# Softmax of landmark queries over all keys: two pairs of heads per step, 512 keys at a time, with a maximum per chunk

## The diff under test

The unit of work becomes a chunk of 512 keys for two pairs of heads (two of the 32-partition row tiles): 32 units in place of 16 rounds of twice the size. Scores are double-buffered, each chunk has a maximum of its own, the partial products with the values are kept per chunk, and when the four chunks of two pairs are done they are weighted by the exponential of the difference of their maxima and added. VectorE empties one of the eight banks of turned blocks that four units fill. The staging copies on GpSimd go. The router's ranking is spread in halves over more units, and its last five operations move into the `inverse` stage.

The lines taken out are those of the functions of the same names above; they are left out here.

```diff
...
+def kernel3(nc, qbd, KT, V1, tbd, e_bias, comb, rank, picked, GR, TOPG, TOPK, T, M, NPR, ctx):
...
+    CW, KTS = 512, 4
+    NC = T // CW
+    NPP, NU = NPR // 2, NPR // 2 * NC
...
+    e3 = sb("t_e3", [P, 2, 2, CW])
+    e3t = sb("t_e3t", [P, 2, 2, KTS, P])
+    nmx = sb("t_nmx", [P, NPP, 2, NC])
+    sums = sb("t_sums", [P, NPP, 2, NC])
+    low, tot = (sb(f"t_{n}", [P, 2, 2]) for n in ("low", "tot"))
+    wt = sb("t_wt", [P, 2, 2, NC])
+    ttb = sb("t_ttb", [P, NC, P])
+    scaled = sb("t_scaled", [P, 2, NC, P // 2])
+    both_heads = sb("t_both", [P, 2, 32])
+    p3 = ps("t_p3", [P, 2, 2, CW])
+    pt = ps("t_pt", [P, 2, KTS, P])
+    pu = ps("t_pu", [P, NC, P])
+    pw = ps("t_pw", [P, NC, P])
...
+    where = lambda u: (u // NC, u % NC, u % 2)
+    on_act = lambda u: 1 if u % NC == 1 else 2
+    act_copies = lambda u: sum(on_act(v) for v in range(u + 1))
+    dve_copies = lambda u: sum(2 - on_act(v) for v in range(u + 1))
...
+            def scores(u):
+                pp, c, s = where(u)
+                wait(pe, ex_ok, 2 * (u - 1))
+                for q in range(2):
+                    n = 2 * pp + q
+                    rows = slice(32 * (n % 4), 32 * (n % 4) + 32)
+                    mm = nc.tensor.matmul(p3[:, s, q, :], qbd[rows, n, :], KT[rows, n // 4, c * CW:(c + 1) * CW],
+                                          start=True, stop=True, tile_position=(rows.start, 0))
+                mm.then_inc(s_ok, 1)
+            def turn(u):
+                pp, c, s = where(u)
+                pe.wait_ge(ex_ok, 2 * u + 2)
+                for q in range(2):
+                    if u:
+                        if q < on_act(u - 1):
+                            pe.wait_ge(ta_ok, act_copies(u - 1) - (on_act(u - 1) - 1 - q))
+                        else:
+                            pe.wait_ge(tv_ok, dve_copies(u - 1))
+                    for t in range(KTS):
+                        mm = nc.tensor.transpose(pt[:, q, t, :], e3[:, s, q, t * P:(t + 1) * P], ident[:])
                     mm.then_inc(tr_ok, 1)
...
+            def values(u):
+                pp, c, s = where(u)
+                pe.wait_ge(ta_ok, act_copies(u))
+                wait(pe, tv_ok, dve_copies(u))
+                if c == 0:
+                    wait(pe, uc_ok, pp)
+                for t in range(KTS):
+                    for q in range(2):
+                        g = 2 * q + t % 2
+                        mm = nc.tensor.matmul(pu[32 * g:32 * g + 32, c, :], V1[:, 2 * pp + q, c * KTS + t, :], e3t[:, s, q, t, :],
+                                              start=(t < 2), stop=(t >= 2), tile_position=(0, 32 * g))
                 mm.then_inc(u_ok, 1)
...
+            def gather(pp):
+                pe.wait_ge(uc_ok, pp + 1)
+                wait(pe, sc_ok, pp)
+                for c in range(NC):
+                    mm = nc.tensor.transpose(pw[:, c, :], ttb[:, c, :], ident[:])
+                mm.then_inc(w_ok, 1)
+            for u in range(NU + 4):
+                if u < NU:
+                    scores(u)
+                if 0 <= u - 1 < NU:
+                    turn(u - 1)
+                if 0 <= u - 2 < NU:
+                    values(u - 2)
+                if u >= 4 and (u - 4) % NC == NC - 1:
+                    gather((u - 4) // NC)
...
+            def exp(u):
+                pp, c, s = where(u)
+                for q in range(2):
+                    act.wait_ge(mx_ok, 2 * u + q + 1)
+                    if q == 0:
+                        wait(act, tr_ok, 2 * (u - 1))
+                    nc.scalar.activation(e3[:, s, q, :], p3[:, s, q, :], ACT.Exp, bias=nmx[:, pp, q, c:c + 1],
+                                         accum_out=sums[:, pp, q, c:c + 1]).then_inc(ex_ok, 1)
+            def take_turned(u):
+                pp, c, s = where(u)
+                for q in range(on_act(u)):
+                    act.wait_ge(tr_ok, 2 * u + q + 1)
+                    if q == 0:
+                        wait(act, u_ok, u - 1)
+                    nc.scalar.copy(e3t[:, s, q], pt[:, q]).then_inc(ta_ok, 1)
+            def weigh(pp):
+                act.wait_ge(d_ok, pp + 1)
+                nc.scalar.activation(wt[:, pp % 2], wt[:, pp % 2], ACT.Exp).then_inc(we_ok, 1)
+            for u in range(NU + 4):
+                if u < NU:
+                    exp(u)
+                if 0 <= u - 1 < NU:
+                    take_turned(u - 1)
+                if u >= 2 and (u - 2) % NC == NC - 1 and u - 2 < NU:
+                    weigh((u - 2) // NC)
...
+            def route(u):
+                if u == 1:
                     group_scores()
...
+                elif u == 3:
                     choose_groups()
...
+                elif 5 <= u < 5 + E:
+                    count(sc[:], E, [(u - 5) // 2 * 2], [u % 2 == 1])
+                elif u == 5 + E:
+                    chosen(E, TOPK)
+                    lanes.join(0)
+                    nc.vector.tensor_copy(picked[:], rank[:, 1]).then_inc(picked_ok, 1)
+                    both(tt, comb[:], comb[:], rank[:, 1], ALU.mult)
+                    lanes.join(0)
+                    dve.wait_ge(picked_ok, 1)
+            def maximum(u):
+                pp, c, s = where(u)
+                dve.wait_ge(s_ok, u + 1)
+                for q in range(2):
+                    nc.vector.tensor_reduce(nmx[:, pp, q, c:c + 1], p3[:, s, q, :], AX.X, ALU.max, negate=True).then_inc(mx_ok, 1)
+            def take_turned(u):
+                pp, c, s = where(u)
+                for q in range(on_act(u), 2):
+                    dve.wait_ge(tr_ok, 2 * u + q + 1)
+                    wait(dve, u_ok, u - 1)
+                    nc.vector.tensor_copy(e3t[:, s, q], pt[:, q]).then_inc(tv_ok, 1)
+            def compare(pp):
+                z = pp % 2
+                dve.wait_ge(mx_ok, 2 * NC * (pp + 1))
+                step(nc.vector.tensor_reduce(low[:, z], nmx[:, pp], AX.X, ALU.min))
+                wait(dve, sc_ok, pp - 1)
+                tt(wt[:, z], over(low[:, z], NC), nmx[:, pp], ALU.subtract).then_inc(d_ok, 1)
+            def take_values(pp):
+                dve.wait_ge(u_ok, NC * (pp + 1))
+                wait(dve, w_ok, pp)
                 nc.vector.tensor_copy(ttb[:], pu[:]).then_inc(uc_ok, 1)
...
+            def divide(pp):
+                z = pp % 2
+                dve.wait_ge(we_ok, pp + 1)
+                dve.wait_ge(ex_ok, 2 * NC * (pp + 1))
+                step(tt(sums[:, pp], sums[:, pp], wt[:, z], ALU.mult))
+                step(nc.vector.tensor_reduce(tot[:, z], sums[:, pp], AX.X, ALU.add))
+                step(nc.vector.reciprocal(tot[:, z], tot[:, z]))
+                step(tt(wt[:, z], wt[:, z], over(tot[:, z], NC), ALU.mult))
+                dve.wait_ge(w_ok, pp + 1)
+                tt(scaled[:], pw[:].rearrange("p c (q x) -> p q c x", q=2), wt[:, z].unsqueeze(3).to_broadcast([P, 2, NC, P // 2]),
+                   ALU.mult).then_inc(sc_ok, 1)
+                dve.wait_ge(sc_ok, pp + 1)
+                step(nc.vector.tensor_reduce(both_heads[:], scaled[:].rearrange("p q c (r e) -> p q e (c r)", r=2), AX.X, ALU.add))
+                step(tt(tbd[:, 2 * pp:2 * pp + 2, :].rearrange("p q (h d) -> p q h d", h=2),
+                        both_heads[:].rearrange("p q (h d) -> p q h d", h=2),
+                        bmask[:].unsqueeze(1).unsqueeze(3).to_broadcast([P, 2, 2, 16]), ALU.mult))
+            for u in range(NU + 5):
+                if u < NU:
+                    maximum(u)
+                if 0 <= u - 1 < NU:
+                    take_turned(u - 1)
+                if u >= 2 and (u - 2) % NC == NC - 1 and u - 2 < NU:
+                    compare((u - 2) // NC)
+                if u >= 3 and (u - 3) % NC == NC - 1 and u - 3 < NU:
+                    take_values((u - 3) // NC)
+                if u >= 5 and (u - 5) % NC == NC - 1:
+                    divide((u - 5) // NC)
+                route(u)
...
             def find_shares():
+                both(nc.vector.tensor_reduce, s1[:], comb[:], AX.X, ALU.add)
+                both(ts, s1[:], s1[:], 1e-20, None, ALU.add)
+                both(nc.vector.reciprocal, s1[:], s1[:])
+                both(ts, s1[:], s1[:], SCALE, None, ALU.mult)
+                both(tt, comb[:], comb[:], over(s1[:], E), ALU.mult)
                 for k in range(TOPK):
                     of_choice(share[:, k], comb[:], k)
```

More of the change, by code:

```diff
@@ L1388, in _ @@
             step(tt(Vb[:], pt[:], over(cm[:], P), ALU.mult))
-def kernel3(nc, qbd, KT, V1, tbd, e_bias, comb, rank, picked, GR, TOPG, TOPK, SCALE, T, M, NPR, ctx):
+def kernel3(nc, qbd, KT, V1, tbd, e_bias, comb, rank, picked, GR, TOPG, TOPK, T, M, NPR, ctx):
     sb = lambda name, shape, dt=F32: ctx.enter_context(nc.sbuf_tensor(name, shape, dt))
@@ L1395, in kernel3 @@
     sem = lambda name: nc.alloc_semaphore(name=name)
-    NT = T // P
-    HT = T // 2
+    CW, KTS = 512, 4
+    NC = T // CW
+    NPP, NU = NPR // 2, NPR // 2 * NC
     ident = sb("t_ident", [P, P])
```

(54 more changed lines are left out.)

## The program it belongs to

```python
Q_l = Q.reshape(b, H, M, n // M, HD).mean(axis=-2)   # M = 64 landmarks
K_l = K.reshape(b, H, M, n // M, HD).mean(axis=-2)
kernel1 = softmax(einsum('bhnd,bhmd->bhnm', Q, K_l))
kernel2 = softmax(einsum('bhmd,bhkd->bhmk', Q_l, K_l))
kernel3 = softmax(einsum('bhmd,bhnd->bhmn', Q_l, K))  # 64 rows, 2048 keys
SV = (kernel1 @ iterative_inv(kernel2)) @ (kernel3 @ V)
```

## Baseline

| | us |
|---|---|
| median of 3 | 2596.93 |
| profiled execution, time | 2602.73 |
| profiled execution, span | 2600.8 |
| PE busy, whole span | 2001.7 |
| DVE busy, whole span | 1640.8 |
| 1657 to 1665: granted PE clock | 0.79 |
| 1665 to 1677: granted PE clock; PE busy, DVE busy of 12 us | 1.00; 9.01, 8.82 |
| 1720 to 1790: granted PE clock; PE, DVE, ACT busy of 70 us | 0.95; 57.74, 43.55, 34.91 |
| first score product of the stage starts | 1649.9 |
| last write of the stage's result starts | 1794.99 |

### One profiled run, no edit

One profiled execution on the slowest core, in us unless ns is written; L12 is line 12 of the kernel. 1 busy time (PEld: TensorE's weight loads), 2 busy tenths in 40 slices (PEclk: granted clock), 3 DMA queues, 4 the chain that ended last, 5 costly groups with the idle time before them and its releaser, 6 DMA issues. The chain is left out here.

```text
span 2600.8 us, 34292 instructions
## 1 busy us (share of the span) xinstructions
PE 2001.7 (77%) x11807; PEld 1096.9 (42%) x11807; DVE 1640.8 (63%) x3948; ACT 983.4 (38%) x1830; POOL 486.7 (19%) x554
## 2 busy tenths in 40 slices
PE   0029997899999999999996188686308989899986
PEld 0016651233333333333331055354208956688843
DVE  8964438787878778787820994574004389444446
ACT  1113320266666666666675022253002345322200
POOL 1210003000000000000000420111760067466610
PEclk9999995699999999999998589798558989999988
DMA  2036656602020201202001641001220053455565
GB/s 79 33 124 210 206 182 225 216 1 75 1 74 1 75 25 51 75 1 75 1 10 58 205 147 68 1 1 65 107 99 1 1 185 99 128 168 167 185 250 186
DMA packets 170570, 251.13 MB, mean 97 GB/s; under 512 B 18946, under 2 KB 140674, under 8 KB 168738
## 3 DMA queue, kind: packets, MB, share of 16 engines
q1 hardware_dynamic: 137666, 171.20, 20.9%
q0 software_dynamic: 20064, 65.16, 6.8%
q10 hardware_dynamic: 12672, 12.58, 1.4%
HBM read 124.49 MB, written 124.01 MB: 96 GB/s over the span
## 5 line engine op out<-in xcount | busy, mean ns | idle before, releaser
L942 ACT ACTIVATE c_prob<-c_pst 128x512 f32<-128x512 f32 (+1 forms) x1152 | 585.9, 577 | 431.5 <-PE c_pst L897 225.1
L971 DVE TENSOR_REDUCE c_mx<-c_pf 128x1 f32<-128x512 f32 x768 | 498.8, 684 | 45.0 <-PE c_pf L872 43.2
L872 PE MATMUL c_pf<-c_ka,c_qa 97*128 97x512 bf16 (+3 forms) x1280 | 444.1, 375 | 59.6 <-DVE c_mx L971 25.2
L897 PE MATMUL c_pst<-c_qa,c_ka 100*128 100x512 bf16 (+3 forms) x1280 | 418.8, 352 | 15.2 <-ACT c_prob L942 5.4
L913 PE MATMUL c_po<-c_prob,c_vh 128*32 128x512 f32 (+3 forms) x2560 | 290.1, 539 | 0.0
L968 DVE CUSTOM_DVE_ANT_0 c_spare<-c_pf,c_cut 128x128 f32<-128x128 f32 (+3 forms) x512 | 240.7, 483 | 67.0 <-PE c_pf L872 66.4
L872 PEld LDWEIGHTS c_pf<-c_ka,c_qa 97*128 97x128 bf16 x1280 | 124.0, 98 | 305.4 <-DVE c_mx L971 166.1
L897 PEld LDWEIGHTS c_pst<-c_qa,c_ka 100*128 100x128 bf16 x1280 | 123.6, 98 | 285.5 <-ACT c_prob L942 208.0
L857 POOL DMA_DIRECT2D s_att<-c_att x8 | 4.3, 537 | 928.6 <-DVE c_att L1005 928.6
L1646 POOL DMA_INDIRECT s_parts<-x_yr,x_tags x144 | 139.5, 969 | 87.6 <-DVE x_yr L2316 64.2
L1852 DVE SCALAR_TENSOR_TENSOR i_X<-i_pm,i_eyes 128x512 f32<-128x512 f32 x48 | 32.6, 690 | 176.1 <-PE i_pm L1755 175.8
(11 more groups left out here) (339 smaller groups left out, 3219.5 us busy)
## 6 DMA issues: line engine op xcount, KB each, us to landing
s_slots<-c_zero POOLq DMA_DIRECT2D x6, 3264.0 KB, 12.6
x_xr<-s_slots SPq DMA_DIRECT2D x72, 272.0 KB
x_rows<-s_parts SPq DMA_DIRECT2D x8, 2048.0 KB, 8.7
c_qa<-s_qs SPq DMA_DIRECT2D x32, 384.0 KB
c_ka<-s_ks SPq DMA_DIRECT2D x32, 384.0 KB
s_vs<-b_va SPq DMA_DIRECT2D x32, 256.0 KB, 3.5
c_vh<-s_vs SPq DMA_DIRECT2D x8, 1024.0 KB, 13.8
s_qs<-b_parts SPq DMA_DIRECT2D x16, 384.0 KB, 3.1
```

What stands on the lines that cost most here:

```text
L872: nc.tensor.matmul(pf[:, i % NF, 0:kn], qa[0:R0, s, hh, qt * P:(qt + 1) * P], ka[0:R0, s, hh, k0:k0 + kn], start=True, stop=True).then_inc ...
L897: mm = nc.tensor.matmul(pst[:, u % NS, at:at + qn], ka[0:R1, s, hh, kt * P:(kt + 1) * P], qa[0:R1, s, hh, qb * QB + q0:qb * QB + q0 + qn], ...
L942: nc.scalar.activation(prob[:, g % NP, hh, 0:w], pst[:, u % NS, 0:w], ACT.Exp).then_inc(exp_ok, 1)
L971: nc.vector.tensor_reduce(mx[:, fh, qt, part:part + 1], pf[:, a % NF, 0:kn], AX.X, ALU.max).then_inc(max_ok, 1)
```

## Expected

No engine was full; one TensorE order through ScalarE and back bound the kernel, with VectorE the limit at first after the change. Start 12 plus 9, ranking 62.6, then 4.5, 28 and drain 7 gave 123 to 124 us; program 2577, range 2563 to 2592.

## On the chip

The kernel needs nearly the same time, 0.49% more.

The program became slower: 2611.62 us (median of nine runs, 2605.89 to 2616.15) against 2597.64 us of the kernel before, a ratio of 1.0049 (95% interval 1.0039 to 1.0059). In the profiled execution the span is 2610.5 us for 2600.8. The stage itself, from its first score product (1648.4) to its last write (start 1804.5), takes 156.1 us for 145.1: these 11.0 us are the whole difference of the two spans (9.7) and a little more.

The account below looks back on a forecast made before the run.

Parts of the forecast that it names:

- The sum: Whole stage: the forecast's unit times added up, 123 to 124 us against 145, 21 less.
- The overlap of the two row tiles: Score passes on TensorE: half the passes per unit, 1.8 us, or 0.9 if two row tiles run at once.
- The warning: TensorE two thirds busy between ranking steps, clock stays 1.2 GHz: unit 5.3 us, stage 178, program 2630; slower given 0.06.
- The step for the last ten units: Last ten units of the stage, after ranking: 2.8 us each, 28 us in all.
- drain: End of the stage, after the last units: 7 us.
- start and units 0 to 4: First five units of the stage: 12 us plus some 9 of group choice.
- units 5 to 20 (ranking): Sixteen units that rank, VectorE the limit: 3.9 us each, 62.6 in all.
- units 21 to 31: Units after ranking: one of 4.5 us, then ten at 2.8, 28 us.
- the division and the copies: VectorE work per four units (copy, taking of values, weighting, reduction, seven small steps): 4.3 us, so 1.07 a unit.
- The reduction of four chunks from 512 to 64 columns: VectorE, once per four units: the reduction after the weighting, about 0.7 us.
- an exponential with a bias and a sum over 512 columns: ScalarE, two per unit: 0.58 us each; with two copies like them about 2.3 us.
- The five operations moved into the `inverse` stage: Operations moved into the inverse may return up to 3 us, though TensorE and GpSimd bind there.

## Looking back

### Why the prediction was wrong

**The main cause of the slowdown is TensorE's clock.** The sum took every product at 2.4 GHz and gave the low clock no term; in the changed kernel the clock fell to 1.2 GHz once per group of four units and stayed there for about half of the time (a mean of 0.76 is 48% at 0.50; granted 0.76 and 0.73 in two windows, 1680 to 1740 and 1740 to 1784 us, where the kernel before had 1.00 and 0.92). With 29 useless transposes per group in TensorE's two waits and nothing else changed, the clock is 1.00 in both windows, the stage falls from 156.1 to 140.0 us and the program from 2611.62 to 2593.18 us, 0.21% below the kernel before. The Trainium skill (TensorE: Matmul & The Clock Gate, section HAM oscillation — how this bites in real kernels) tells of a loop that waits for data in every turn and so starts every turn at the low clock; this trace agrees, with its clock of 0.76, though here the waits are for VectorE.

**Two things made the clock fall, and both came with the change.** First the pauses: VectorE handles four units' results in one lump of 2.84 us (1705.64 to 1708.48), the maxima of a later unit wait behind it and behind the ranking, and TensorE stands still for 2.52 us and soon again for 1.47 us. In the steady part of the kernel before TensorE waited as long only once, 2.25 us at the end of the ranking, and there too its clock fell: in the trace of the kernel before

```profile
1761.57 6.73 PE L1471 MATMUL t_p<-x_rows,t_qst 128*128 128x512 f32 x8 [2.25 <-ACT t_e L1523]
```

where the same products take 3.67 us at the full clock. Second the row tiles: with score products of the same length on one 32-row tile the clock was 0.63, and stayed at 0.50 even through 26 us of unbroken work; with all 128 rows it was 0.97. When one of TensorE's pauses was filled with products on 32 rows, the clock fell in a stretch where TensorE had worked 12.82 of 13 us, with no wait over 0.2 us before the fall. Putting the scores back on all rows made them 0.85 us longer per unit and yet took 12 us off the stage (156.1 to 144.1) and 8.3 us off the program. The overlap of the two row tiles, which the forecast took at 0.9 us a unit, thus cost more in clock than it gave.

**The warning was in the forecast, at 6%.** It gave as the strongest way to slower that TensorE is only two thirds busy between ranking steps and its clock stays low, with 5.3 us a unit and 2630 us. The price of a unit was near (5.86 us from the scores at 1758.10 to those at 1763.96, at the half clock). So was the share: with both pauses filled, TensorE's own work at the full clock, without the filling, was 43.4 of 60 us from 1680 to 1740, or 72%. The 80% that the changed kernel shows is the same work stretched by the low clock. What was wrong is "stays": the clock fell and came back in every group, low for about half of the stage, so the time lay between the sum and this rival. The kernel before had TensorE busy 84% in that window, at a clock of 1.00.

**The step for the last ten units, "2.8 us each, 28", failed by more than the clock.** Read from the starts of each unit's first exponential (the drain from that of unit 31 on):

| part of the stage | forecast | changed kernel | with both pauses filled |
|---|---|---|---|
| start and units 0 to 4 | 21 | 22.7 | 22.7 |
| units 5 to 20 (ranking) | 62.6 | 80.3 | 69.2 |
| units 21 to 31 | 32.5 | 44.3 | 38.0 |
| drain | 7 | 8.8 | 10.1 |
| sum | 123.1 | 156.1 | 140.0 |

Of the 33 us missed, at least 16 are the clock (last two columns; the filling itself costs some time, 2.4 us of the drain among it). Most of the other 17 are order, not work. Even at the full clock a group of four units without ranking takes 14.93 us (first exponentials at 1754.52 and 1769.45) and not 11.2. TensorE's own work in it is 10.9 us, near the forecast; the rest is 3.5 us of filling, where it would have waited, and 0.5 us of waits that are left. While the ranking runs, VectorE works 52.10 of 60 us (1680 to 1740), or 3.8 us a unit, as the forecast has it (3.9), but a unit takes 4.3 us. The forecast spread the division and the copies over the four units as 1.07 us each and compared averages; they come in one piece, in front of the maxima, on an engine that takes its work in order, and with two score buffers TensorE cannot run further ahead (no run had more buffers, or the lump split). With the division left out, 21 us of VectorE's work, the stage became 18.8 us shorter. Its clock was a little higher (0.80 and 0.81), which accounts for some 3 or 4 us of that, an estimate from the 16 us that the filling gave for 0.24 to 0.27 of clock. So most of the lump was exposed.

**Sizes.** Units 0 to 4 came near the forecast. The reduction of four chunks from 512 to 64 columns takes 1.07 us and not 0.7, and an exponential with a bias and a sum over 512 columns 0.69 us and not 0.58, the mean of another stage's. The Trainium skill (ScalarE: Activation LUTs, section What ACT_TABLE_LOAD costs) gives a duration for an activation with a bias from memory that comes to an estimated 0.71 us; the trace's 0.69 is near it. Both sizes are small beside the terms above. That two row tiles overlap was right (1.13 us for four passes). The five operations moved into the `inverse` stage cost little, at most 1.6 us: the last product of that stage moved by 11.1 us, the last write of this one by 9.5.

The medians lie 14.0 us apart and the profiled executions 9.5, mostly because that of the kernel before was 5 us slower than its median. Where in the program those 5 us went was not followed up.

### What to carry to other kernels

Work that is gathered into one lump per group on an in-order engine is not paid by its average: look which wait of the next unit stands behind it, and split it or put it behind the operation that others wait for (neither was tried here). Before work is taken off TensorE, ask what its clock will do: products that use fewer rows, and a pause in every group, here put the rest of TensorE's work at half speed for about half of the time. A busy share that was read at the low clock hides this, so read it together with the clock. Where the granted clock of a stage is between its two levels, read it in windows of 2 us, and fill the pauses with useless products on all 128 rows as a test: it shows at once how much of the time is the clock's.

### What the runs showed of the hardware

- The rows in use weigh on the clock. With score products on one 32-row tile TensorE was busy 26.00 of 26 us and was granted 0.50; with 128 rows it was granted 1.00 over 4 us of which it worked 1.28. At the start of the stage, with the same order of work, the clock rose within 5 us of the first score product with scores on 128 rows, and 16 us after it in the changed kernel, though TensorE worked without a break from 1653 us on.
- It is the rows that a product takes up, not those whose weights are other than zero: the scores on all 128 rows had zeros outside the block of 32.
- Work on 32 rows does not rule the full clock out: in one stretch 9.00 of 9 us with scores on one 32-row tile were granted 1.00. But two of the four falls from 1670 to 1790 us lasted 40 us there, and the others 3; with scores on 128 rows, in the same stretch, they lasted 3 and 7 us.
- Waits of 1.47 us with scores on 32-row tiles were followed by the half clock in some groups and not in others (scores of 2.08 and of 1.13 us right after them, in the same kernel). With scores on 128 rows none of 1.47 us was, but one of 1.92 us was, and so were the three of over 2.2 us, two of them in the kernel before.
- The times of the changed kernel are spread more than those with the clock held: nine runs within 10.3 us (2605.89 to 2616.15), ten runs with both pauses filled within 2.0 us (2592.25 to 2594.22). That the clock is the reason is not shown: ten runs with scores on all rows, at 0.97 and 0.92, lie within 6.7 us.
